# Attention stacks of the first unit built by TensorE selection matmuls

### What is the reference?

```python
def mha(xq, xkv, Wq, bq, Wk, bk, Wv, bv, Wo, bo, causal):
    q, k, v = heads(xq @ Wq + bq), heads(xkv @ Wk + bk), heads(xkv @ Wv + bv)
    s = q @ k.T / 4                     # per head, 256 x 256
    if causal: s = where(tril, s, min)
    return concat(softmax(s) @ v) @ Wo + bo

h = mha(layernorm(x), layernorm(x), *layer1, causal=True)
x = x + mha(h, ctx, *layer2, causal=False)
z = layernorm(x)
top2 = top_k(z @ W_gate + b_gate, 2)    # of 8 experts, weights as they are
x = x + sum_e w_e * (relu(z @ W1[e] + b1[e]) @ W2[e] + b2[e])
```

### Which lines change?

For sequence 0 in layer one, the stacks are no longer filled by transfers. ScalarE builds 16 selection matrices of 128 x 128 (`sel`) from the identity; TensorE multiplies them with the staging tile (new jobs `sk` for keys, `sq` for queries, four of each, each of four matmuls), and ScalarE and VectorE copy the PSUM banks into the stacks. The jobs of the opening have other ticks, the filler matmuls behind ticks -3, 3, 4 and 5 go, weight pair 3 is loaded at the start, weight 2's low part moves to GpSimd, and splits, context splits and some GpSimd fills have other places.

```diff
-BOTH_HALVES = (0, 1)
+BOTH_HALVES = (1,)
+SEL_BANKS = {("sk", 0): T_BANKS, ("sk", 1): T_BANKS + 1, ("sq", 0): 3, ("sq", 1): 7,
+             ("sk", 2): T_BANKS, ("sk", 3): T_BANKS + 1, ("sq", 2): T_BANKS, ("sq", 3): T_BANKS + 1}
-WARM_AFTER = {-19: 6, -3: 8, 3: 1, 4: 1, 5: 1, 6: 1, 7: 1, 8: 1}
+WARM_AFTER = {-19: 6, 6: 1, 7: 1, 8: 1}
...
-    -19: [("xt", 0)], -5: [("k1", 0)], -4: [("k1", 1)], -3: [("q1", 0), ("q1", 1), ("v1", 0)],
-    -2: [("xt", 1), ("foldb", 0), ("fold", 0), ("k1", 2)], -1: [("k1", 3)], 1: [("q1", 2)], 2: [("q1", 3)], 3: [("v1", 1)],
+    -19: [("xt", 0)], -9: [("k1", 0)], -8: [("q1", 0)], -7: [("k1", 1)], -6: [("sk", 0)], -5: [("sk", 1)],
+    -4: [("sq", 0)], -3: [("sq", 1)], -2: [("q1", 1)], 0: [("sk", 2)], 1: [("sk", 3), ("xt", 1)], 2: [("sq", 2)],
+    3: [("sq", 3), ("k1", 2)], 4: [("k1", 3), ("v1", 0)], 5: [("q1", 2)], 6: [("q1", 3), ("foldb", 0), ("fold", 0)],
+    8: [("v1", 1)],
...
-POOL_SPLITS = {3, 5, 6, 7, 8, 9, 10, 13, 15, 17, 18, 19}
+POOL_SPLITS = {2, 3, 5, 6, 7, 8, 9, 10, 13, 15, 17, 18, 19}
-    -6: [2], 0: [3], 8: [4, 5, 6], 12: [7], 15: [8], 18: [9], 20: [10], 21: [11], 27: [12], 29: [13], 32: [14],
+    -12: [2], 6: [3], 9: [4, 5, 6], 12: [7], 15: [8], 18: [9], 20: [10], 21: [11], 27: [12], 29: [13], 32: [14],
-LOADS_AT = {-2: [3], 12: [4], 17: [5], 21: [6], 25: [7], 35: [8], 38: [9], 54: [10]}
-LN1_STATS, LN1_NORM = -5, -3
-CTX_SPLIT = (3, 5)
+LOADS_AT = {12: [4], 17: [5], 21: [6], 25: [7], 35: [8], 38: [9], 54: [10]}
+LN1_STATS, LN1_ROOT, LN1_NORM = -11, -10, 0
+MINUS_REST = -9
+CTX_SPLIT = (7, 10)
...
+                if name == "sk":
+                    act.wait_ge(minus_col, 2)
+                    nc.scalar.activation(stack_k[0][0:ROWS, stack_places(number), 0, :], g[0:ROWS], ACT.Identity,
+                                         bias=minus[0:ROWS, 0:1]).then_inc(high[name], 1)
+                elif name == "sq":
+                    nc.scalar.activation(stack_q[0][:, stack_places(number), :], g, ACT.Copy).then_inc(high[name], 1)
...
+                    if u == 0:
+                        staging = staging_q if name == "q1" else staging_k
+                        nc.scalar.activation(staging[:, 0, f, :], g[:, 0, :], ACT.Identity,
+                                             bias=bias[:, col + f:col + f + 1]).then_inc(high[name], 1)
+                        return
...
+                nc.scalar.activation(place, source.to_broadcast([P, PAIRS, P // BLOCKS, copies]), ACT.Copy) \
+                    .then_inc(sel_set, 1)
...
+                if name == "sk":
+                    nc.vector.tensor_scalar(stack_k[0][ROWS:P, stack_places(number), 1, :], g[ROWS:P],
+                                            minus[ROWS:P, 0:1], None, ALU.add).then_inc(read[name], 1)
+                elif name == "sq":
+                    nc.vector.tensor_copy(stack_q[0][:, stack_places(number), :], g).then_inc(read[name], 1)
...
+            nc.vector.memset(sel.bitcast(F32), 0.0).then_inc(sel_zero, 1)
...
+                elif name in ("sk", "sq"):
+                    if number == 0:
+                        pe.wait_ge(sel_set, 4)
+                    f, base = number // 2, KEY_SEL if name == "sk" else QUERY_SEL
+                    staging, low = (staging_k, K_LOW) if name == "sk" else (staging_q, Q_LOW)
+                    pe.wait_ge(read["k1" if name == "sk" else "q1"], f + 1)
+                    for j in range(2):
+                        p = 2 * (number % 2) + j
+                        nc.tensor.matmul(g[:, j * S:(j + 1) * S], sel[:, base + p, :], staging[:, 0, f, :],
+                                         start=True, stop=False)
+                        last = nc.tensor.matmul(g[:, j * S:(j + 1) * S], sel[:, base + PAIRS + p, :],
+                                                staging[:, low, f, :], start=False, stop=True)
```

### Where does the old version spend its time?

How to read it: one execution, slowest core, us unless ns; L and a number is a source line. 1 busy time by engine, 2 the same in 40 slices (tenths; PEclk the granted TensorE clock), 3 DMA queues, 4 the chain that set the end, 5 groups by cost and what they waited for, 6 DMA issues and landing times.

```text
span 166.1 us, 3449 instructions; the slowest of 8 cores (161.0 to 166.1 us)
## 1 busy us (share of the span) xinstructions
PE 152.1 (92%) x1235; PEld 131.0 (79%) x1235; DVE 103.9 (63%) x323; ACT 92.7 (56%) x184; POOL 75.0 (45%) x89
## 2 busy tenths in 40 slices
PE   6999998488879999995999999999999999999991
PEld 5878887366658788854977677697999999999991
DVE  1368353999799937994569795412955855652443
ACT  3046161736867989542869675878443354635430
POOL 8748963795997965511300000114361514453410
PEclk9999999999999999998699999999999999999999
DMA  4998897587263636695271000000000000100001
GB/s 118 255 290 243 220 210 243 133 204 181 91 142 124 190 128 146 135 296 128 43 167 48 2 0 6 2 4 0 0 0 4 0 2 4 63 0 0 4 0 63
DMA packets 15708, 16.15 MB, mean 97 GB/s; under 512 B 1515, under 2 KB 14539, under 8 KB 15691
## 3 DMA queue, kind: packets, MB, share of 16 engines
q1 hardware_dynamic: 15611, 15.86, 36.1%
q10 hardware_dynamic: 80, 0.07, 0.1%
HBM read 7.98 MB, written 0.52 MB: 51 GB/s over the span
## 4 chain that ended last, share of the span: by engine, by line
PE 73%; DMA 10%; DVE 6%; SPq 4%; ACT 3%; issue 1%; ACTq 0%; POOL 0%; DVEq 0%; POOLq 0%
PE g_bank L810 21%; PE s_bank L810 11%; PE t_bank L986 8%; PE o_bank L1007 8%; PE s_bank L973 8%; PE o_bank L800 7%; DMA stack_q<-staging_q 4%; PE g_bank L818 4%; DMA raw_own<-in_w 3%; DMA stack_q<-mrow 3%; SPq L346 2%; PE g_bank L928 2%; SPq L362 2%; PE g_bank L934 1%; DVE s_bank L644 1%
## 5 line engine op out<-in xcount | busy, mean ns | idle before, releaser
L500 ACT ACTIVATE prob<-t_bank 128x384 f32<-128x384 f32 (+1 forms) x64 | 32.8, 543 | 10.7 <-PE t_bank L986 9.2
L973 PE MATMUL s_bank<-stack_k,stack_q 128*128 128x256 f32 x128 | 29.4, 314 | 5.5 <-DVE mx L644 4.5
L973 PEld LDWEIGHTS s_bank<-stack_k,stack_q 128*128 128x128 f32 x128 | 19.7, 193 | 11.8 <-issue 7.6
L986 PE MATMUL t_bank<-stack_q,stack_k 128*128 128x256 f32 x128 | 26.4, 296 | 2.5 <-DMA stack_q<-mrow 1.9
L986 PEld LDWEIGHTS t_bank<-stack_q,stack_k 128*128 128x128 f32 x128 | 19.6, 193 | 4.9 <-DMA stack_q<-mrow 2.3
L477 POOL TENSOR_TENSOR staging_q<-raw_own,staging_q 128x512 fp32r<-128x512 f32 x10 | 13.0, 1296 | 22.8 <-ACT staging_q L561 22.7
L637 DVE TENSOR_REDUCE mx<-s_bank 128x2 f32<-128x512 f32 x32 | 20.7, 685 | 2.3 <-PE s_bank L973 1.9
L810 PE MATMUL g_bank<-act_t,w_up 128*128 128x256 f32 x132 | 17.6, 283 | 0.0
L810 PEld LDWEIGHTS g_bank<-act_t,w_up 128*128 128x128 f32 x132 | 16.3, 188 | 0.7 <-issue 0.4
L406 POOL TENSOR_TENSOR rstd<-rstd,cst 128x2 f32<-128x2 f32 x4 | 3.1, 774 | 28.3 <-DVE rstd L619 27.3
L800 PE MATMUL o_bank<-staging_q 128*128 128x512 f32 x47 | 14.6, 454 | 1.4 <-POOL staging_q L410 1.4
(11 more groups left out here) (146 smaller groups left out, 290.7 us busy)
## 6 DMA issues: line engine op xcount, KB each, us to landing
stack_k<-w_down SPq DMA_DIRECT2D x24, 128.0 KB, 3.0
stack_q<-staging_q SPq DMA_DIRECT2D x8, 256.0 KB, 4.7
sums<-in_w SPq DMA_DIRECT2D x4, 512.0 KB, 5.3
raw_own<-in_w SPq DMA_DIRECT2D x4, 512.0 KB, 4.6
stack_q<-staging_q SPq DMA_DIRECT2D x16, 128.0 KB, 2.7
prob<-in_watt SPq DMA_DIRECT2D x3, 512.0 KB, 7.3
x_in<-in_x SPq DMA_DIRECT2D x2, 256.0 KB, 4.3
prob<-in_ctxT SPq DMA_DIRECT2D x1, 512.0 KB, 11.4
```

What stands on the lines that cost most here:

```text
L500: nc.scalar.activation(prob[:, h % HALF, low:], t_bank[n % 2][:, low:], ACT.Exp, scale=HD ** -0.5) \
L973: return nc.tensor.matmul(s_bank[g % 2][:, c * S:(c + 1) * S], stack_q[q][:, at(h), c * P:(c + 1) * P], stack_k[q][:, at(h), h % 2, :], st ...
L986: return nc.tensor.matmul(t_bank[n % 2][:, col:col + S], stack_k[u % B][:, at(h), h % 2, c * P:(c + 1) * P], stack_q[u % B][:, at(h), :], ...
```

### What were the times without the change?

| | |
|---|---|
| median of 3 runs | 166.88 us (166.79 to 167.72) |
| the profiled execution, core 4, its span | 166.1 us (all cores 161.0 to 166.1) |
| PE (TensorE) busy | 152.1 us, 92% |
| DVE (VectorE) busy | 103.9 us, 63% |
| ACT (ScalarE) busy | 92.7 us, 56% |
| POOL (GpSimd) busy | 75.0 us, 45% |
| chain that ended last | PE 73%, DMA 10%, DVE 6%, SPq 4%, ACT 3% |
| DMA in 6 to 12 us | 99% of 16 engines |

### What did the forecast say?

The opening, up to the load the first exponents wait for, was taken as the bound. TensorE's 2.8 us of fillers plus 1.73 and 1.48 us idle, less 4.3 us added, left at most 1.7; 1.0 kept: 166.9 - 1.0 = 165.9 us, range 163.5 to 168.0.

### Did it help?

New time over old: 1.0388, so slower.

The changed kernel takes 173.62 us (median, 173.26 to 174.72) against 167.30 us of the kernel before in the same rounds: ratio 1.0388, 95% interval 1.0339 to 1.0438, or 6.3 us more. The forecast was 165.9 us, range 163.5 to 168.0. One of the four runs was in a slower state of the chip and is left out of the ratio, which is why it is not quite the quotient of the two medians. The profiled execution spans 171.5 us on core 3 (all cores 167.8 to 171.5).

A forecast was written before the change was run, and what follows sets the result against it.

The forecast's parts named there:

- The stack transfers leave the path: Opening, sequence 0's stacks: their transfers no longer delay the first scores, which come about 5 us earlier, mostly paid back afterwards.
- What is added: 32 matmuls at 0.135 us and six copies of 0.69 us: Opening: selection matmuls of 256 columns add 4.3 us to TensorE, and more copies add 4.1 us to VectorE.
- Net work falls by at most 1.7 us, of which 1.0 is kept: TensorE, opening: 2.8 us of fillers and idle 1.73 and 1.48 us go, 4.3 us come; 1.0 us gain kept.
- Everything behind keeps its order, so the gain goes to the end undiminished: After the opening: order is unchanged, so the full 1.0 us gain reaches the end, 166.9 to 165.9 us.
- The strongest way to the other side: Opening: GpSimd's bunched work and later second-layer weight splits delay load and first exponents 1.5 to 2 us; slower-by-over-1% chance 0.17.

### Why was the prediction wrong?

Three events mark the opening below: the first maxima (TensorE transposes the row maxima of the first eight heads), the fourth load (weight pair 4, which overwrites the raw place of weights 4 and 5 and so waits for their splits) and the first exponent. Their times are medians of the eight cores in one profile of each kernel.

The main cause of the 6.3 us is the order of the jobs around the first scores, not the selection matmuls. With all added matmuls and copies kept and only the order put back, the kernel was 1.4% slower than before and no longer 3.9% (170.06 against 168.14 us). With no selection at all, but the weight splits, the context splits and the values of sequence 1 at the new ticks, the kernel before became 2.4% slower (171.62 against 167.77 us).

- *The stack transfers leave the path.* Right. The first scores came at 17.1 us and not 23.8 (medians of the cores); I had said about 5 us earlier.
- *What is added: 32 matmuls at 0.135 us and six copies of 0.69 us.* About right: 0.12 us from one selection matmul to the next, 0.69 to 0.76 us a copy.
- *Net work falls by at most 1.7 us, of which 1.0 is kept.* This is the step that failed. It summed busy time and took the idle time for the part that could be won, as if the order in which four queues meet each other had no cost. In place of a gain of 1.0 us the fourth load, at which nearly the whole loss stands, went out 7.2 us later. From first scores to first maxima it is 9.8 us before and 21.0 us after, because the values, the fold, the transposes and the projections of sequence 1 had filled a wait that the transfers made (TensorE ran without a gap from 15.55 to the first scores at 23.39 us), and now each stands between two scores and passes through VectorE or ScalarE in their order. The fold, a product of two weight matrices, shows it best: on ScalarE the last query part stands behind the fold's evacuation, VectorE's low part behind that, and the values of sequence 1 need its bank, so TensorE waited 1.69 us for it. Moving the fold alone from tick 6 to tick 1 brought the maxima 3.7 us forward and the time from 3.9% to 2.2% over before.
- *Everything behind keeps its order, so the gain goes to the end undiminished.* The second half is right, for a loss: from the fourth load's weights to the end it is 123.4 to 124.3 us in every kernel run here (differences of medians; on single cores 121.7 to 126.8). The first half is wrong. Before, ScalarE's copies of weights 4 and 5 ran at 30.6 us on the slowest core, ahead of the first maxima, and the load went out when VectorE had split weight 4. At tick 9 they stand behind the maxima's copy and the issue of its transfer, 0.95 us on ScalarE's queue, and so the load that reuses their raw place goes out 4.5 us behind the maxima and not 1.8. In the changed kernel they could not have run that early in any case, as the copy of weight 4 overwrites what the values of sequence 1 read, and these end at 38.09 us. The splits' new places alone, weight and context splits, put into the kernel before, cost 1.3% (169.81 against 167.77 us) with the maxima where they had been. The Trainium skill, PSUM — Partial Sum Buffer, section Engine vs sequencer instructions, states it as the rule: "ScalarE/VectorE/GpSimdE queues are strict FIFO." By that rule a copy that has been ready for microseconds waits for whatever the list puts ahead of it, and the trace agrees: the copy starts 0.1 us after the issue ends.
- *The strongest way to the other side: GpSimd's remainders and later weight splits delay load and exponent by 1.5 to 2 us, 168.6 us.* The mechanism was right and was given too little: the exponent stands 2.6 us behind its shifted scores and not 0.54, the load 2.7 us further behind the maxima, and the maxima themselves are 4.5 us late, which the forecast had not at all. Of its two waits the load is the one that counts: with the context split of sequence 1 put ahead of the weight splits the exponent came 2.4 us earlier and the time stayed at 3.6% over before.
- *The clock.* The forecast had no term for it. Six of eight cores fell to between 0.58 and 0.78 from 24 to 30 us after a stretch in which TensorE was half idle (3.05 of 6 us busy on core 3), and their first exponent stands at a median of 45.3 us, against 43.4 on the two that kept 1.00 and 38.0 before. With 19 fillers in the waits all cores kept it there, yet the fourth load went out 6.1 us later than before and not 7.2, and the time stayed at 3.9% over before (174.30 against 168.14 us). So in the opening the clock takes 1 to 2 of the 7 us; it follows from the order, all eight cores being at 1.00 in this stretch with the old order back, and is an addition, not the main cause.

Adding up at the fourth load, which goes out 7.2 us late: 4.5 us are there at the maxima, from jobs between the scores (moving the fold gave back 3.7 us on the changed kernel; moving the values cost 2.0 us on the kernel before, there for the most part through a clock of 0.72 on seven of eight cores; they overlap), and 2.7 us come from the place of the splits behind the maxima. No run put the splits alone back in the changed kernel. Open is what makes up the 1.4% that remain in the old order. Its first scores come 1.6 us later than before, its fourth load goes out 1.0 us later, 0.1 us behind the last stack transfer of sequence 1 on SyncE's queue, and from that issue to its weights being taken it is 5.6 us and not 4.5; no run took these apart. It is not the clock: cores that kept 1.00 until 156 us span 164.4 us with the old order back and 162.4 before (medians).

### What carries over to other kernels?

Before taking a wait away, list what runs in it: work that fills a wait is free there, and has to be paid where it is moved to. Then follow, on each in-order queue, who stands ahead of the instruction that releases the next load or overwrites a buffer; copies and splits moved behind the maxima and a transfer's issue cost 2 us here. Look also at what the moved work wrote over or read: here the splits could go no earlier than the values. An earlier first score is worth nothing if the load that the rest of the kernel follows comes later.

### What did the runs show of the hardware?

- The issue of the first 8 KB transfer of the row maxima holds ScalarE's queue for 0.95 to 0.97 us on odd cores and 1.08 to 1.10 us on even ones, in all eight kernels profiled, and that of the next ones 0.50 to 0.54 us; copies behind it wait.
- The granted clock differs from core to core for one program with equal work: from 24 to 30 us cores 1 and 4 of the changed kernel had 1.00, cores 0 and 3 had 0.72, though TensorE had been as idle on all four from 18 to 24 us (3.05 to 3.24 of 6 us busy). Six projection matmuls took 1.44 us on core 3 in that stretch, and 0.87 us later at 1.00. A value of 0.72 over six microseconds is a mean of the two levels, 1.2 and 2.4 GHz: from 45 to 48 us core 3 had 0.50.
- The granted clock can fall in another place when it is held in one: on core 2 of the changed kernel with 19 fillers it was 1.00 from 24 to 30 us and 0.72 from 84 to 90, where that core had 0.73 and 1.00 without them. Whether the one brought the other isn't shown, as falls between 78 and 90 us are found without fillers too (0.72 on core 4 of the kernel before).
- A 512 KB weight load takes the longer, the closer it follows the stack transfers. From its issue to its weights being taken it is 4.2 to 4.3 us in the changed kernel, where SyncE had issued the last stack transfer 2.2 to 2.3 us before, 4.5 to 5.2 us in the kernel before (0.1 to 1.1 us), and 5.1 to 6.5 us with the old order back (0.1 us). No run varied this distance alone.
